# A graph layer with adjacency products: the order of the first stages on each engine

### What does this kernel compute?

```python
h = relu(layernorm(x))                       # rows of x, eps 1e-5
u = par_u[0]*par_u[1] * (diag_u[:, None] * h[:2048] @ W_u) + h[:2048]
i = par_i[0]*par_i[1] * (diag_i[:, None] * h[2048:] @ W_i) + h[2048:]
e = concatenate([u, i])
g = adj @ (adj.T @ e)                        # adj is 5120 x 5120, float32
out = x + layernorm(g) * gamma + beta + h
```

### What does the change do?

Only the order of calls changes. VectorE runs all five centrings before the variance sums and the sums that make e; ScalarE runs relu and square of all chunks before the roots, and the relus of h last; TensorE runs all products with W before the first chunk's projection. In the first strip, VectorE turns the third chunk before it adds the halves of t.

```diff
@@ scalar
-                for n in range(CHUNKS + 5):
-                    if n == 2:
+                for c in range(CHUNKS):
+                    relu_x(c)
+                    square_x(c)
+                    if c == 1:
                         copy_affine()
-                    for lag, step in ((0, relu_x), (0, square_x), (2, copy_hT), (2, root_x), (5, relu_h)):
-                        if 0 <= n - lag < CHUNKS:
-                            step(n - lag)
+                    if c >= 2:
+                        copy_hT(c - 2)
+                for c in range(CHUNKS):
+                    root_x(c)
+                    if c < 2:
+                        copy_hT(CHUNKS - 2 + c)
+                for c in range(CHUNKS):
+                    relu_h(c)
@@ vector
-                for n in range(CHUNKS + 4):
-                    for lag, step in ((0, center_x), (4, sum_e), (2, var_x)):
+                for c in range(CHUNKS):
+                    center_x(c)
+                    if c == 1:
+                        scale_diag()
+                for n in range(CHUNKS + 2):
+                    for lag, step in ((0, var_x), (2, sum_e)):
                         if 0 <= n - lag < CHUNKS:
                             step(n - lag)
-                    if n == 1:
-                        scale_diag()
@@ vector, first strip
                 turn_chunk(0, 0, 0)
                 turn_chunk(0, 0, 1)
+                turn_chunk(0, 0, 2)
                 add_halves(0, 0)
-                turn_chunk(0, 0, 2)
                 turn_chunk(0, 0, 3)
                 turn_t(0, 0)
@@ tensor
-                for n in range(CHUNKS + 4):
+                for n in range(CHUNKS + 1):
                     for lag, step in ((0, turn_h), (1, times_w)):
                         if 0 <= n - lag < CHUNKS:
                             step(n - lag)
-                    if 0 <= n - 4 < CHUNKS:
-                        pe.wait_ge(e_made, n - 3)
-                        project_chunk(0, 0, n - 4)
+                for c in range(CHUNKS):
+                    pe.wait_ge(e_made, c + 1)
+                    project_chunk(0, 0, c)
```

### What does the profiler show before the change?

How to read it: one execution, slowest core, us unless ns; L and a number is a source line. 1 busy time by engine, 2 the same in 40 slices (tenths; PEclk the granted TensorE clock), 3 DMA queues, 4 the chain that set the end, 5 groups by cost and what they waited for, 6 DMA issues and landing times.

```text
span 390.0 us, 10754 instructions
## 1 busy us (share of the span) xinstructions
PE 377.3 (97%) x4510; PEld 202.8 (52%) x4510; DVE 275.4 (71%) x267; ACT 210.4 (54%) x415; POOL 153.3 (39%) x160
## 2 busy tenths in 40 slices
PE   7799999999999999999999999999999999999985
PEld 6665554545545364545545364545545364545354
DVE  5959753998777576877677577768777576877136
ACT  4825672966654729283654729283654728283032
POOL 3775642633623614606143350606143350615013
PEclk9999999999999999999999999999999999999999
DMA  7999999999999999999898989889898989100002
GB/s 236 351 349 349 348 348 349 349 349 347 348 348 348 348 349 348 321 291 322 257 329 285 312 295 317 291 281 320 261 326 283 314 297 314 36 0 2 2 29 109
DMA packets 106071, 107.79 MB, mean 276 GB/s; under 512 B 2376, under 2 KB 104776, under 8 KB 106056
## 3 DMA queue, kind: packets, MB, share of 16 engines
q1 hardware_dynamic: 105760, 107.55, 86.2%
q10 hardware_dynamic: 296, 0.02, 0.1%
HBM read 106.25 MB, written 1.31 MB: 276 GB/s over the span
## 4 chain that ended last, share of the span: by engine, by line
PE 91%; POOL 3%; DVE 3%; DMA 1%; ACT 1%; issue 0%; ACTq 0%; DVEq 0%; POOLq 0%
PE t_ps L656 42%; PE acc L674 36%; PE acc L686 9%; POOL resid L308 2%; POOL at L285 1%; DMA at<-in_L_gnn_diag_i_dram 1%; PE acc L646 1%; PE acc L735 1%; DVE at L482 1%; PE t_ps L735 1%; PE acc L742 0%; DVE a_in L575 0%; DVE at L481 0%; ACT e_sb L360 0%; DVE a_in L590 0%
## 5 line engine op out<-in xcount | busy, mean ns | idle before, releaser
L522 DVE STREAM_TRANSPOSE at<-a_in 128x1024 f32<-128x1024 f32 x160 | 184.4, 1209 | 44.2 <-issue 23.1
L280 POOL TENSOR_TENSOR moved<-a_in,zero_sb 32x512 f32<-32x512 f32 x114 | 117.5, 1031 | 188.2 <-DMA a_in<-in_adj_dram 181.0
L656 PE MATMUL t_ps<-a_in,e_sb 128*64 128x256 f32 x1600 | 177.2, 380 | 0.0
L656 PEld LDWEIGHTS t_ps<-a_in,e_sb 128*64 128x64 f32 x1600 | 113.1, 137 | 69.5 <-issue 14.5
L674 PE MATMUL acc<-at,t_rep 32*64 32x512 f32 x2560 | 142.7, 590 | 0.8 <-DVE t_rep L542 0.8
L389 ACT COPY moved<-a_in 32x512 f32<-32x512 f32 x190 | 116.9, 615 | 11.9 <-DMA a_in<-in_adj_dram 7.4
L674 PEld LDWEIGHTS acc<-at,t_rep 32*64 32x64 f32 x2560 | 54.6, 132 | 86.4 <-issue 85.0
L401 ACT COPY tT_q<-tT_sb 32x256 f32<-32x256 f32 x160 | 64.5, 403 | 19.1 <-DVE tT_sb L535 15.7
L394 ACT COPY tT_hi<-t_ps 64x256 f32<-64x256 f32 x20 | 7.4, 369 | 115.6 <-PE t_ps L656 115.6
L527 DVE STREAM_TRANSPOSE at_last<-moved 128x2048 f32<-128x2048 f32 x19 | 43.0, 2265 | 1.9 <-POOL moved L280 1.9
L535 DVE TENSOR_TENSOR tT_sb<-t_ps,tT_hi 64x512 f32<-64x512 f32 x20 | 13.6, 681 | 40.5 <-ACT tT_hi L394 40.5
(11 more groups left out here) (71 smaller groups left out, 93.2 us busy)
## 6 DMA issues: line engine op xcount, KB each, us to landing
a_in<-in_adj_dram SPq DMA_DIRECT2D x100, 1024.0 KB, 8.4
resid<-in_x_dram SPq DMA_DIRECT2D x5, 256.0 KB, 4.2
out_dram<-a_in SPq DMA_DIRECT2D x5, 256.0 KB, 2.0
at<-in_L_gnn_W_u_dram SPq DMA_DIRECT2D x2, 16.0 KB, 3.5
at<-in_L_gnn_W_i_dram SPq DMA_DIRECT2D x2, 16.0 KB, 3.3
at<-in_L_gnn_par_u_dram ACTq DMA_DIRECT2D x1, 0.0 KB
at<-in_L_gnn_par_i_dram ACTq DMA_DIRECT2D x1, 0.0 KB
at<-in_L_gnn_diag_u_dram ACTq DMA_DIRECT2D x1, 8.0 KB, 4.0
```

The lines of the kernel that those rows point to most:

```text
L280: gp.tensor_tensor(dst, src, zero, ALU.subtract).then_inc(last_moved[b], 1)
L522: v.transpose(dst, src).then_inc(turned[b][g], TURN // 2)
L656: ins = t.matmul(t_ps[o:o + D, b, 0:W], e_sb[:, c * CHUNK + r, :], a_in[:, slot, r, :], start=(c == 0 and r < 2), stop=(c == CHUNKS - 1 an ...
```

### How fast was the old version?

| | |
|---|---|
| time, median of 3 runs | 391.74 us (391.71 to 393.05) |
| profiled execution | 392.05 us, its span 390.0 us |
| TensorE matmul busy | 377.3 us, 97% of the span |
| VectorE busy | 275.4 us, 71% |
| ScalarE busy | 210.4 us, 54% |
| GpSimd busy | 153.3 us, 39% |
| DMA | 107.79 MB, mean 276 GB/s |
| granted TensorE clock, mean | 0.999 |

### What happened to the run time?

Run time went down by 0.59%.

The kernel after the change takes 389.63 us (median of 4 runs, 389.47 to 389.96) against 391.73 us before on the same chip. The ratio is 0.9941 with a 95% interval of 0.9927 to 0.9954: faster by 2.1 us in the medians and by 0.59%, 2.3 us, in the ratio, where 1.2 us was forecast.

What follows compares the result with a forecast made beforehand. TensorE, 97% busy, was taken to bound the kernel. Projection 0.9 us sooner and the turn about 0.5 us gave a first application 1.3 us sooner; nearly all kept, 391.74 - 1.2 = 390.5 us, range 389.6 to 391.9.

Steps and rivals of the forecast that it cites:

- the end of the first projection: TensorE, before the first application: projection unbroken from 18.7 us, ending near 27.8 instead of 28.68, 0.9 us sooner.
- the prediction's own 1.2 us: Fifth chunk: its relu, diagonal and transpose come about 1.2 us sooner without two variance sums of 0.67 us.
- What bounds the kernel: TensorE, 97% busy, almost without waits after the first application begins; the change is worth that application's shift, nearly all kept.
- The variance sums ahead of the fifth centring: VectorE: two sums of 0.67 us stand ahead of the fifth centring; without them its relu comes about 1.2 us sooner.
- TensorE's stretch: Products all done at about 18.7 us, then the projection unbroken, needing 1.88 + 7.13 us, to near 27.8.
- The turn ahead of the halves: VectorE, first strip: with the third turn moved ahead, t_rep follows ScalarE's spread, about 0.5 us more gained.
- The strongest way to a slower end: Late sums make the third turn hold the halves' addition until about 30; first application near 35.5, time 392.3 us.
- The margin left on the next strip: Strip 1's last chunk stays tied to its load, but that branch had over a microsecond to spare.
- GpSimd's row chain: Fed by the fifth e, about 1.2 us sooner; its last 6.22 us would end near 33.7.
- the likeliest outcome: Whole kernel: time within 0.5% of before, chance 0.87.

### Why was the prediction right in its mechanism and short in its size?

The main cause of the gain is the order on VectorE: all five centrings now stand ahead of the variance sums. Starts are counted here from VectorE's copy of the parameters, which begins when the load of the diagonal has landed. Two of those sums put back among the centrings, with all else of the change kept, cost 1.72 us of the 2.52 us by which the change brings the first application of a strip forward (27.96 us after that copy before, 25.44 after, 27.16 with the sums back); VectorE's and ScalarE's new order of the first stages, put alone into the kernel before, brought the same 1.72 us. In time, as ratios to the kernel before: 0.998 with the sums back (391.24 us) and 0.9945 with that order of VectorE and ScalarE alone (390.42 us), against 0.9941 for the whole change (389.63 us).

The step of the prediction that failed is a size: the end of the first projection, forecast 0.9 us sooner, came 2.02 us sooner (19.61 us after the copy instead of 21.63). The sums among the centrings were put at 1.2 us and cost 1.72; grouping TensorE's matmuls was put at nothing and gave 0.30; and the prediction's own 1.2 us had shrunk to 0.9 in its sum (products done at 18.7 where its terms give 18.55, 7.13 us of busy time where the chain has 7.05, and 27.71 rounded to 27.8).

- **What bounds the kernel: right.** The prediction said that the change is worth the shift of TensorE's first application and that the end keeps nearly all of it. In seven traces the last addition starts 351.38 or 351.39 us after the first application, whatever was moved ahead of it. The span's end follows less exactly, 354.9 to 356.0 us after it, as the last stores differ.

- **The variance sums ahead of the fifth centring: the right cause, mis-sized.** The prediction let the fifth chunk come 1.2 us sooner, two sums of 0.6 us each. It comes 1.87 us sooner, counted from the parameter copy (7.41 us to 5.54). The missing 0.7 us are in the centrings themselves: with the sums gone, the second operation of the fourth and fifth takes 0.82 us each instead of 1.23 and 1.11. These operations read two SBUF tensors while GpSimd multiplies by the diagonal, and in the profile the two engines take turns. The timeline of the kernel after (start us, us, engine, line, operation) shows GpSimd's products and VectorE's centrings:

```profile
9.39 1.49 POOL L285 TENSOR_TENSOR at<-at 128x512 f32<-128x512 f32 x1
...
10.61 0.82 DVE L489 SCALAR_TENSOR_TENSOR at<-at,resid 128x512 f32<-128x512 f32 x1
10.84 1.49 POOL L285 TENSOR_TENSOR at<-at 128x512 f32<-128x512 f32 x1
...
12.06 0.82 DVE L489 SCALAR_TENSOR_TENSOR at<-at,resid 128x512 f32<-128x512 f32 x1
```

  and the timeline of the kernel before the second operation of the first, the fourth and the fifth centring, with the product ahead of the fourth:

```profile
4.23 0.69 DVE L482 SCALAR_TENSOR_TENSOR at<-at,resid 128x512 f32<-128x512 f32 x1
...
10.54 1.04 POOL L285 TENSOR_TENSOR at<-at 128x512 f32<-128x512 f32 x1
...
10.90 1.23 DVE L482 SCALAR_TENSOR_TENSOR at<-at,resid 128x512 f32<-128x512 f32 x1
...
13.35 1.11 DVE L482 SCALAR_TENSOR_TENSOR at<-at,resid 128x512 f32<-128x512 f32 x1
```

  The first centring, before GpSimd has a product to make, takes 0.69 us. In the kernel before GpSimd's product ends at 11.58 us and the centring at 12.13; after the change a product ends at 10.88 (9.39 + 1.49) and the centring at 11.43. Each time VectorE ends 0.55 us behind GpSimd, as if it started its work when the other has finished. With the two sums put back among the centrings 1.23 and 1.10 us returned. A later start, as the sums had made it, met a product that had just begun; now the centring begins when the product is nearly over, and the longer one is GpSimd's third product (1.49 us instead of 1.04). Nothing hung on that here: TensorE, which takes up these products, worked without a gap from 11.78 us on. The Trainium skill, "SBUF — State Buffer", section "Who interferes with whom", says that a VectorE instruction with two SBUF inputs contends with a GpSimd instruction that reads SBUF, and that whichever comes first blocks the other. The 0.55 us agree with that: 0.82 or 1.23 us is the wait plus the same rest.

- **TensorE's stretch: one term put at nothing.** The prediction had the products done at about 18.7 us and gave the projection 1.88 + 7.13 us, the parts of the broken order added up. The products ended at 18.16 us although the diagonal landed 0.3 us later, and the projection took 8.78 us as one stretch. With the first projection put back among the products the first application came 0.30 us later: the last two products and the projection then took 10.92 us on TensorE instead of 10.61. The old order goes between products and projection twice more; what in this costs the time is not shown. Yet TensorE's new order alone, on the kernel before, gave nothing (392.07 us, ratio 0.9997): there ScalarE's old list made the last copy of a transpose 0.32 us late, and TensorE waited for it. With ScalarE's new list and the sums back among the centrings the 10.61 us stood, so the 0.30 us belong to both lists together.

- **The turn ahead of the halves: right.** About 0.5 us was forecast; with the turn put back the first application came 0.50 us later. The time could not show it (389.82 us against 389.63, four runs of each).

- **The strongest way to a slower end did not come.** It let the third turn hold the addition of the halves until about 30 us. The turns were done in time: VectorE waited 0.27 us for the halves and added them at 27.42 us.

- **The margin left on the next strip: right, but thin.** The prediction gave that branch over a microsecond to spare. Strip 1's last chunk lands when it did before (ScalarE's moves of it start at 39.18 us against 39.32). Its t_rep is ready at 53.0 us after the change, and TensorE takes it up at 53.69: 0.7 us are left of 1.4 (54.5 and 55.92 in the kernel before).

- **GpSimd's row chain: sooner, and nothing waited for it.** The prediction let GpSimd's last additions end near 33.7 us, where it also put the first application. They ended at 33.20 us, 0.4 us behind the start of the first application at 32.78, so that start does not hang on them.

Put together, what the three parts cost when each is undone is 1.72 + 0.30 + 0.50 = 2.52 us, the whole shift from the parameter copy; each part is read from one profiled execution. The forecast of 1.3 us held 0.5 for the turn and 0.9, rounded down, for what measured 2.02 (1.72 + 0.30); so the likeliest outcome, within 0.5%, was missed by the size of the projection's earlier end.

### What carries over to other kernels?

Where several engines hand chunks on to each other ahead of a long bound stage, let the engine at the head run the step that feeds the others for all chunks first, and put its own later steps behind: here two sums of 0.6 us among the centrings cost TensorE 1.72 us. Grouping the matmuls of one kind paid here only when their inputs were there, 0.30 us in the changed kernel and nothing in the old one, where another engine's list made the last input late. To judge shifts of half a microsecond in a span of 390 us, take a fixed event that every trace's chain passes and count from it; the last addition then followed the first application within 0.01 us, while the times of four to ten runs could not tell 0.5 us.

### What did the runs show of the hardware beyond expectation?

- VectorE's centring and GpSimd's row product did not run side by side: the centring's second operation takes 0.69 us with GpSimd idle and 0.82, 1.05, 1.11 or 1.23 us when it meets a product, and then ends 0.55 us behind the product, in the kernel before and in the one after. Moving an operation that has nothing to do with GpSimd changed who waits.
- The small load of the diagonal stands in the chain of every trace, and its landing differs between executions (VectorE's copy starts from 6.66 to 7.39 us), more than two of the three parts of this change are worth.
- One stretch of five projected chunks takes 8.78 us, while the same five with a product between the first and the second take 1.88 + 7.06 us beside the product's own 1.09.
